# Attention over edge chunks: order of TensorE's second pair and of VectorE's steps at a tile's end

**Profile.** How to read it: one execution, slowest core, us unless ns; L and a number is a source line. 1 busy time by engine, 2 the same in 40 slices (tenths; PEclk the granted TensorE clock), 3 DMA queues, 4 the chain that set the end, 5 groups by cost and what they waited for, 6 DMA issues and landing times. The chain is left out here.

```text
span 3881.5 us, 61976 instructions
## 1 busy us (share of the span) xinstructions
PE 2713.3 (70%) x16391; PEld 1497.4 (39%) x16392; DVE 2628.4 (68%) x4558; ACT 1680.7 (43%) x5461; POOL 2379.9 (61%) x2433
## 2 busy tenths in 40 slices
PE   0008587935888889888885378777777787777773
PEld 0007577823544455454443133333333233333331
DVE  6529633214665666666664588888888888888884
ACT  3405534002222222232221266666666666666661
POOL 4040144437777777777774777777767676766762
PEclk9999977757999999999998588888988888888886
DMA  7100010035666666666673111011111001011100
GB/s 263 36 10 0 14 47 8 8 32 149 169 174 168 170 174 168 167 174 170 162 175 78 28 17 16 17 16 17 15 16 17 16 15 16 15 16 15 16 14 13
DMA packets 154108, 272.56 MB, mean 70 GB/s; under 512 B 82849, under 2 KB 101778, under 8 KB 152483
## 3 DMA queue, kind: packets, MB, share of 16 engines
q0 software_dynamic: 98784, 237.54, 25.6%
q1 hardware_dynamic: 53579, 18.26, 2.2%
q10 hardware_dynamic: 1688, 16.01, 1.0%
HBM read 245.69 MB, written 26.75 MB: 70 GB/s over the span
## 5 line engine op out<-in xcount | busy, mean ns | idle before, releaser
L1688 POOL DMA_INDIRECT att_hs<-h_table,att_ids x896 | 1026.7, 1146 | 421.8 <-issue 260.9
L1323 POOL DMA_INDIRECT shf_rows<-sheaf_table,shf_ids x896 | 887.8, 991 | 300.3 <-issue 292.0
L1738 PE MATMUL att_sum_ps<-att_e,all_const 128*128 x1808 | 960.4, 681 | 139.4 <-DVE att_sum_ps L1902 139.4
L1815 ACT ACTIVATE att_e<-att_wa_ps,att_hs 128x32 f32<-128x32 f32 x3584 | 652.1, 403 | 248.5 <-PE att_wa_ps L1723 248.5
L1373 PE MATMUL shf_sum_ps<-shf_rows,shf_spread_msg 128*128 x1792 | 704.2, 527 | 2.7 <-DVE shf_spread_msg L1524 2.7
L1738 PEld LDWEIGHTS att_sum_ps<-att_e,all_const 128*128 128x128 f32 x1808 | 384.5, 218 | 633.3 <-issue 617.3
L1920 DVE TENSOR_TENSOR att_e<-att_w_ps,att_hs x336 | 404.5, 1216 | 126.2 <-PE att_w_ps L1730 84.6
L1373 PEld LDWEIGHTS shf_sum_ps<-shf_rows,shf_spread_msg 128*128 128x128 f32 x1792 | 325.2, 197 | 216.7 <-issue 59.4
L1824 ACT ACTIVATE att_e<-att_e 128x1024 f32<-128x1024 f32 x224 | 260.6, 1164 | 220.0 <-DVE att_e L1943 220.0
L1730 PE MATMUL att_w_ps<-att_w,att_ea_t 128*128 128x512 bf16 x672 | 212.5, 400 | 192.0 <-DVE att_e L1920 192.0
L1943 DVE TENSOR_TENSOR att_e<-att_e x224 | 294.2, 1354 | 3.8
(11 more groups left out here) (351 smaller groups left out, 3791.5 us busy)
## 6 DMA issues: line engine op xcount, KB each, us to landing
ea_parts<-early_ea_parts ACTq DMA_DIRECT2D x11, 1420.0 KB
shf_rows<-sheaf_table,shf_ids POOLq DMA_INDIRECT x896
att_hs<-h_table,att_ids POOLq DMA_INDIRECT x896, 2.5
early_ea<-in_edge_attr SPq DMA_DIRECT2D x11, 568.0 KB, 10.4
sheaf_table<-n_hot SPq DMA_DIRECT2D x25, 204.0 KB, 1.9
chunk_lists<-off_no_lists SPq DMA_DIRECT2D x2, 972.0 KB
shf_flat<-chunk_lists POOLq DMA_DIRECT2D x2, 972.0 KB, 5.6
att_flat<-chunk_lists POOLq DMA_DIRECT2D x2, 972.0 KB, 5.4
```

Of the source, the lines that this page charges most:

```text
L1323: pool.indirect_dma_start(rows[:, q, e, :], None, g.table_d[:], bass.IndirectOffsetOnAxis(ids[:, q, e:e + 1], 0)).then_inc(gathered[q % 2] ...
L1688: pool.indirect_dma_start(hs[:, q % EA_SETS, e, :], None, g.h_d[:], bass.IndirectOffsetOnAxis(ids[:, q % EA_SETS, e:e + 1], 0)).then_inc(g ...
L1738: mm = pe.matmul(sum_ps[:], g.const[:, C_EYE:C_EYE + P], slots(k + 3, r, r + 1).rearrange("p r i a j -> p (r i a j)"), start=False, stop=F ...
L1815: mul = act.activation(e12[:, b % 4, 2 * PAIRS_DVE + r, i].rearrange("p a j -> p (a j)"), wa_ps[:, r, i * 2 * D:(i + 1) * 2 * D], ACT.Copy ...
```

**Old kernel.**

| | us |
|---|---|
| median of 3 runs | 3898.51 (3886.71 to 3901.73) |
| the profiled execution's own time | 3883.13 |
| its span | 3881.5 |
| TensorE matmul busy | 2713.3 (70%) |
| VectorE busy | 2628.4 (68%) |
| GpSimd busy | 2379.9 (61%) |
| ScalarE busy | 1680.7 (43%) |

**Computes.**

```python
w_m = (efeat @ W_msg + b_msg).reshape(E, in_f, -1)
w_a = (efeat @ W_attn + b_attn).reshape(E, in_f, -1)
h_src = feat[src][:, :, None]
e1 = w_m * h_src
e2 = w_a * h_src
seg_max = segment_max(e2, dst)
ex = exp(e2 - seg_max[dst])
attn = ex / segment_sum(ex, dst)[dst]
ft = segment_sum(e1 * attn, dst)
return ft.sum(axis=1)
```

**Change tried.** On TensorE the second pair of the next chunk is weighed ahead of the second half of the sums. On VectorE the copies that swap the running maximum stand between the pairs of a tile's first chunk; at the tile's end the two copies of the sums alternate with the closing steps; waits for completion stand where the data is used; the load of the tile's chunk count is moved from behind the copies to ahead of the first chunk.

```diff
@@ -1763,8 +1763,8 @@
                             weigh_act(k + (b + 1), b + 1)
                             add(k + b, 0)
                             weigh(k + (b + 1), b + 1, 0)
+                            weigh(k + (b + 1), b + 1, 1)
                             add(k + b, 1)
-                            weigh(k + (b + 1), b + 1, 1)
                             turn(k + (b + 2), (b + 2) % 4)
                         pe.reg_add(k_reg, k_reg, 4)
                     k = pe.snap(k_reg)
@@ -1775,9 +1775,8 @@
                         add(k + b, 0)
                         if b < 3:
                             weigh(k + (b + 1), b + 1, 0)
+                            weigh(k + (b + 1), b + 1, 1)
                         add(k + b, 1)
-                        if b < 3:
-                            weigh(k + (b + 1), b + 1, 1)
                         if b < 2:
                             turn(k + (b + 2), b + 2)
                     pe.reg_add(k_reg, k_reg, 4)
@@ -1863,7 +1862,7 @@
 
             @block.vector
             def _(dve):
-                free(dve, counts_ready, ea_t_ready, sums_done, sums_done, sums_done, exped, exped, wa_used,
+                free(dve, chain_f, counts_ready, ea_t_ready, sums_done, sums_done, sums_done, exped, exped, wa_used,
                      *[w_used] * (PAIRS_DVE * EA_SETS), *[w_done] * (2 * PAIRS_DVE))
                 c = Chain(dve, chain0)
                 dve.wait_ge(w_in, 16 * ATT_LOADS)
@@ -1901,19 +1900,25 @@
                     sums = sum_ps[:].rearrange("p (i a j) -> p i a j", i=D, a=2)
                     dve.tensor_tensor(sums, sums, decay.broadcast_to([P, D, 2, D]), ALU.mult).then_inc(scaled, 1)
 
-                def finish(c, at):
+                def finish(c, at, keep, load):
+
                     sums = sums_all[:, at, :].rearrange("p o (i a j) -> p (o i) a j", i=D, a=2)
                     grid = ratio[:].rearrange("p (i j) -> p i j", i=D)
-                    c.step(dve.tensor_scalar(grid, sums[:, :, 1, :], 1e-30, None, ALU.max))
-                    c.step(dve.reciprocal(ratio[:], ratio[:]))
+                    c.sync()
+                    c(dve.tensor_scalar(grid, sums[:, :, 1, :], 1e-30, None, ALU.max))
+                    keep()
+                    c.sync()
+                    c(dve.reciprocal(ratio[:], ratio[:]))
+                    load()
+                    c.sync()
                     c.step(dve.tensor_tensor(grid, grid, sums[:, :, 0, :], ALU.mult))
-                    c.step(dve.tensor_reduce(ft[:, at, :].rearrange("p o d -> p (o d)"), ratio[:].rearrange("p (i j) -> p j i", i=D), AX.X, ALU.add))
+                    c(dve.tensor_reduce(ft[:, at, :].rearrange("p o d -> p (o d)"), ratio[:].rearrange("p (i j) -> p j i", i=D), AX.X, ALU.add))
 
                 def keep_sums(c, k, at):
                     dve.wait_ge(sums_done, k + 4)
-                    c.step(dve.tensor_copy(sums_all[:, at, :].rearrange("p o c -> p (o c)"), sum_ps[:]))
-
-                def step(c, k, swap):
+                    c(dve.tensor_copy(sums_all[:, at, :].rearrange("p o c -> p (o c)"), sum_ps[:]))
+
+                def step(c, k, swap, loaded):
 
                     def pair(p):
                         dve.wait_ge(w_done, k * PAIRS_DVE + (p + (2 * PAIRS_DVE + 1)))
@@ -1923,13 +1928,19 @@
                                           .unsqueeze(3).broadcast_to([P, 2, D, 2 * D]), ALU.mult).then_inc(w_used, 1)
 
                     pair(0)
+                    if swap is not None:
+                        swap[0]()
                     pair(1)
                     products(k, 0)
+                    if swap is not None:
+                        swap[1]()
+                    if loaded is not None:
+                        dve.wait_ge(chain_t, loaded)
                     rescale(k)
                     pair(2)
                     products(k, 1)
                     if swap is not None:
-                        swap()
+                        swap[2]()
                     dve.wait_ge(w_used, k * PAIRS_DVE + (PAIRS_DVE * EA_SETS + PAIRS_DVE))
                     dve.wait_ge(wa_used, k + 2)
                     grid = best[:].rearrange("p r (i j) -> p r i j", i=D)
@@ -1956,35 +1967,46 @@
                     with dve.Fori(0, TILES) as t:
                         k, was = dve.snap(k_reg), dve.snap(was_reg, min_val=1, max_val=TILES + 1)
                         done = r * TILES + t
-                        ct, cf = Chain(dve, chain_t, done * 4), Chain(dve, chain_f, done * 4)
+                        ct, cf = Chain(dve, chain_t, done * 4), Chain(dve, chain_f, done * 4 + 1)
                         now = bass.ds(t + 2, 1)
-
-                        def swap():
-                            top = e2(k, CHUNK, CHUNK + 1)
-                            ct.step(dve.tensor_copy(top_all[:, bass.ds(was, 1)], top))
-                            ct.step(dve.tensor_copy(top, top_all[:, now]))
+                        chunks = dve.value_load(counts_of(r)[:, bass.ds(t, 1)], min_val=2, max_val=2 * SPOTS - 1)
+                        first, top = k, e2(k, CHUNK, CHUNK + 1)
+
+                        def keep_top():
+                            ct(dve.tensor_copy(top_all[:, bass.ds(was, 1)], top))
+
+                        def load_top():
+                            ct.sync()
+                            ct(dve.tensor_copy(top, top_all[:, now]))
+
+                        def keep():
+                            keep_sums(ct, first, bass.ds(was, 1))
+
+                        def load():
+                            ct.sync()
+                            ct(dve.tensor_copy(sum_ps[:], sums_all[:, now].rearrange("p o c -> p (o c)")))
 
                         dve.reg_mov(was_reg, t + 2)
                         dve.reg_add(k_reg, k_reg, 1)
-                        step(Chain(dve, chain_k, k * ATT_STEPS), k, swap)
-                        finish(cf, bass.ds(t, 1))
-                        keep_sums(ct, k, bass.ds(was, 1))
-                        ct.step(dve.tensor_copy(sum_ps[:], sums_all[:, now].rearrange("p o c -> p (o c)")))
-                        chunks = dve.value_load(counts_of(r)[:, bass.ds(t, 1)], min_val=2, max_val=2 * SPOTS - 1)
+                        step(Chain(dve, chain_k, k * ATT_STEPS), k, (keep_top, load_top, ct.sync), None)
+                        finish(cf, bass.ds(t, 1), keep, load)
+                        assert ct.n == 4 and cf.n == 4, (ct.n, cf.n)
                         with dve.Fori(1, chunks):
                             k = dve.snap(k_reg)
                             ck = Chain(dve, chain_k, k * ATT_STEPS)
-                            step(ck, k, None)
+                            step(ck, k, None, done * 4 + 4)
                             assert ck.n == ATT_STEPS, ck.n
                             dve.reg_add(k_reg, k_reg, 1)
                 k = dve.snap(k_reg)
                 products(k, 0)
                 rescale(k)
                 products(k, 1)
+                dve.wait_ge(chain_f, dve.snap(count * (4 * TILES) + 1))
                 c = Chain(dve, chain0, before)
                 keep_sums(c, k, slice(TILES + 1, TILES + 2))
                 for at in (TILES, TILES + 1):
-                    finish(c, slice(at, at + 1))
+                    finish(c, slice(at, at + 1), lambda: None, lambda: None)
+                c.sync()
                 c.step(dve.tensor_tensor(ft[:, 2:, :], ft[:, 2:, :], spread(any_edge[:], [P, TILES, D]), ALU.mult))
                 c.step(dve.tensor_tensor(ft[:, 2:, :], ft[:, 2:, :], g.x[:], ALU.add))
                 assert before + c.n == END_STEPS, before + c.n
```

**Forecast.** Attention was taken as bound by a ring of engines, not one. VectorE's side gains 75 + 30 + 25 = 130 us, less 30 us for gathers, about 100: 3898.5 to 3798, rounded to 3800 us, range 3760 to 3850.

**Outcome.** The edit saved 3.1% of the run time.

| | before | after |
|---|---|---|
| median of 3 runs, us | 3898.51 (3886.71 to 3901.73) | 3775.06 (3774.16 to 3777.30) |
| the profiled execution, its span, us | 3883.13, 3881.5 | 3777.30, 3775.6 |
| first to last pair of attention, us | 1617.3 | 1495.5 |
| VectorE idle in that stretch, us | 197.8 | 91.8 |
| TensorE busy in it, us, at mean granted clock | 1239.0, 0.86 | 1193.1, 0.90 |

The ratio is 0.9692 (95% interval 0.9659 to 0.9724). The stretch from VectorE's first pair to its last became 121.8 us shorter. Of that, 106.0 us was idle time of VectorE and 15.8 us its busy time. Added up one by one, its operations took 1488 us in either stretch; the busy time fell because operations with no wait between them overlap by some 0.09 us. In the two profiles the stage starts 16 us later after than before, so the spans differ by only 105.9 us; the stages ahead of it were not changed.

A forecast was written before the change was run, and what follows sets the result against it.

The forecast's parts named there:

- The second pair: Tile's middle: weighing it ahead of the 3.60 us of sums removes nearly all of VectorE's 79.9 us wait, about 75 us.
- the way to the other side: TensorE's chain: sums end 0.6 us later, moving rescale and next sums; or gathers already limit; about 3905 us, slower 0.02.
- 112 losses of 0.3 us: Attention's 112 chunks: each loses about 0.3 us, net of the tile ends' gain, if TensorE's rescale and sums limit.
- the 55 us counted for the tile ends: VectorE's tile ends: about 30 us from moving the chunk count's load, about 25 us from fewer completion waits.
- the chunk count's load: 25 tile ends: VectorE's 1.63 us idle, 39.0 us in all, mostly vanishes once moved behind running subtractions; about 30 us.
- The completion waits: Tile ends: interleaving copies with closing steps removes six or seven per tile, 0.15 to 0.3 us each; about 25 us.
- The take-back: Long tiles: masks will wait for GpSimd's gathers, 12.9 us per chunk against VectorE's about 12.1; 30 us off the gain.
- the gathers' ceiling: GpSimd in attention: its waits for VectorE, 156.3 us in all, are the most that any gain can reach.
- The sum: Whole kernel: 130 us on VectorE's side less 30 us leaves about 100 us, 3898.5 to 3798, rounded to 3800.
- the saved stall: Tile ends: VectorE's idle for the load of the chunk count mostly vanishes; about 30 us.
- the small gaps: Tile ends: six or seven waits for completion of 0.15 to 0.3 us go per tile; about 25 us.

**Why the prediction came out right, and where it missed.**

The kernel became 123 us faster (3898.5 to 3775.1 us, ratio 0.9692) mainly because VectorE, which sets the pace of attention, no longer waits for TensorE at the second pair of a chunk: 84.6 us of waits at the pairs became 6.1 us. The stretch from VectorE's first pair to its last became 121.8 us shorter (1617.3 to 1495.5 us), and VectorE was busy in 88% of it before and in 94% after. 3800 us was predicted, range 3760 to 3850.

**The second pair.** The prediction said that this wait (79.9 us in the window it read, 84.6 us in the whole stage) would go, and counted 75 us. With TensorE's order alone changed it was 4.9 us and the kernel took 80 us less (3807.2 against 3887.1). This is two thirds of the gain and is shown. That the later sums would then hold back the rescale was the way to the other side; in that run the rescale waited 0.2 us in all. The traces show the slack: in the kernel before the sums ended at least 3.0 us ahead of the next rescale. With TensorE's new order it was 2.9 us at the median and 0.2 us at the least, so in some chunks little of it is left. The 3905 us named for that way do not come out of its terms: 112 losses of 0.3 us alone would make 3932 us, and less the 55 us counted for the tile ends 3877 us.

**The tile end.** With VectorE's part alone the kernel took 32 us less (3854.8 against 3887.1). Of the prediction's terms, the chunk count's load was put at 30 us. Its idle time fell by 40.0 us, but putting the load back alone cost 17 to 21.5 us, since a reduction of 0.58 us then runs beside each load. The completion waits were put at 25 us. The stretch became 121.8 us shorter, 78.5 us by the pairs' waits and 40.0 us by that idle time, while a new wait of 33.8 us came in (below). So what else left it is 121.8 - 78.5 - 40.0 + 33.8 = 37 us: waits, gaps between steps and 15.8 us less of busy time.

**The take-back: the step that failed.** The prediction took 30 us back because GpSimd's gathers, at 12.9 us per chunk against some 12.1 us of VectorE inside a tile, would hold up the masks, the steps of ScalarE that need a chunk's gathered rows. The masks' wait did grow, from 34.4 to 119.3 us. But with two of eight gathers left out it fell to 18.8 us, all at the stage's start, and the kernel gained only some 9 us (ratio 0.9671 against 0.9692 and 0.9696, with intervals that overlap); between VectorE's first pair and its last it gained 2.4 us (1493.1 against 1495.5). The mask stands in ScalarE's queue ahead of exponentials that had been waiting for VectorE's subtractions: that wait fell from 220.0 to 96.5 us as the masks' rose, and was back at 176.8 us with fewer gathers. One wait replaced the other in time that ScalarE had to spare. With the tile ends a chunk had 1495.5/112 = 13.4 us, more than the gathers' 12.9 us. The gain was not held at the gathers' ceiling either, as GpSimd still waited 29.8 us for VectorE.

What took time back was a wait that the prediction didn't see. The copy of a tile's sums used to stand behind all closing steps, 3.5 us after the subtractions; now it stands behind one operation of 0.29 us, while TensorE is still adding. It waits 33.8 us at 25 tile ends, and 29.9 us of that at the 14 where the first half of the sums took 5.17 to 6.68 us instead of 3.70 us. With the reciprocal (1.75 us) put ahead of it the kernel took 22 us less again (ratio 0.9638). So by luck a false reason stood in for a real cost of nearly the same size; with the gathers at 9 us and this wait forgotten, the sum would have come out at 3777 us, close to the measured time and wrong in its terms.

**The sum.** 75 + 30 + 25 - 30 = 100 us were forecast, 123.4 measured. In the stretch the terms came to 78.5 + 40.0 + 37.1 - 33.8 = 121.8 us, so the saved stall was taken 10 us too low and the small gaps 12 us. TensorE was busy 46 us less for the same work at a mean granted clock of 0.90 instead of 0.86. This isn't a term of its own, but it bears on two: the second pair came late before, and the copy of the sums waits long now, where the first half of the sums was slow.

**What to carry to other kernels.**

When the engine that sets the pace waits for a short piece of work that is queued behind a long one on another engine, and the short one's inputs and buffer are free, put it in front: the gain is the recorded wait, here 80 us of time for 79.7 us of wait. When a step is moved up to alternate with others, look at who produces its input and keep as much independent work ahead of it as there was lateness; the reciprocal ahead of the copy was worth 22 us. A wait on an engine with slack can grow more than threefold and cost next to nothing; take the supposed cause away before giving it a price. Two profiles can also differ in stages that a change does not touch, so compare the stage itself: of the 9 us by the ratios, 2.4 us lay in it.

**What the runs showed of the hardware.**

**A wait between two VectorE operations.** In the kernel before a product at 2640.00 us takes 1.22 us and the rescale behind it starts at 2641.13, 0.09 us ahead of its end, with no wait between them. With a wait for completion between them, at a tile end of the same kernel, the gaps are 0.04 us (a reciprocal at 2676.26 behind 2675.94 + 0.28) to 0.24 us (a copy at 2679.54 behind 2678.72 + 0.58), so such a wait costs about 0.1 to 0.3 us. The Trainium skill (VectorE: DVE Perf Modes, section "The DRAIN you can't avoid") reports copies with a semaphore after each that took no longer than with one at the end. In this kernel the waits do take time, by the gaps just given.

**A register load on VectorE.** The load of a small integer from SBUF stalled VectorE 1.63 us behind a waited copy. Behind a reduction of 0.58 us that nothing waited for, 1.03 us stayed, 1.62 us from the reduction's start. Ahead of a tile's first chunk, behind 2.63 us of subtractions, it left one gap (1.6 us) in the whole stage.

**TensorE's clock behind idle time.** Four rows of sums in the kernel before, eight matmuls of the same shape each:

```profile
2615.53 5.41 PE L1738 MATMUL att_sum_ps<-att_e,all_const 128*128 x8 [1.21 <-DVE att_sum_ps L1902]
...
2621.21 3.60 PE L1738 MATMUL att_sum_ps<-att_e,all_const 128*128 x8
...
2628.83 5.39 PE L1738 MATMUL att_sum_ps<-att_e,all_const 128*128 x8 [1.16 <-DVE att_sum_ps L1902]
...
2655.39 3.70 PE L1738 MATMUL att_sum_ps<-att_e,all_const 128*128 x8 [1.08 <-DVE att_sum_ps L1902]
```

The first starts 3 us behind a stretch of 8.0 us without matmuls. The mean granted clock was 0.68 in it, so it ran partly at the lower of the two levels (1.2 GHz), and 1.00 in the second (2.4 GHz). The third also had 0.68, though the longest gap between matmuls behind the first row was 1.16 us; the fourth had 1.00. So a long idle stretch stands ahead of some slow rows and not of all. These rows are what made the second pair late: all 62 waits at it stood behind a first half of sums of over 4.5 us, 75 chunks had such a half, and of the others none waited. The Trainium skill (TensorE: Matmul & The Clock Gate, section "What's actually happening") describes these two levels, the lower one after idleness; the trace agrees in the first row, and the third shows the lower level behind short gaps as well.

**Gathers beside VectorE.** One gather takes GpSimd 0.94 us at best. In the kernel before, from VectorE's first pair on, 80 of 872 gathers of source rows took 1.8 to 2.0 us, and each of the 80 started within 0.35 us behind the start of one of VectorE's 1.22 us products or maxima of two SBUF tensors (a gather of 1.90 us at 2640.14, the product at 2640.00). Ten more started there and did not take so long. Beside the reciprocal, which has one input, a gather took 0.95 us. The mean is 1.15 us. The Trainium skill (GPSIMD Engine Reference, section "Key points") says that GpSimd shares its SBUF interfaces with VectorE and names operations with two SBUF inputs as the ones that contend; the rows agree.
